# A graph transformer layer on one core: both ends of the kernel rewritten (first weights and tables, last ranks and outputs)

## The diff under test

It leaves the loop over the edges as it is and rewrites what lies before and after it.

First stage: the weights' second half is loaded from ACT's queue, x blocks 1 to 4 from SP's; the attention vectors come as one row each, and PE spreads them over the partitions by a product of a row of ones (`a_spread`). DVE waits for fewer constants and makes `iotap` and `tri` late. Blocks 1 and 2 are normed ahead of 3 and 4. PE runs 12 products of `ident` with itself ahead of `project(0)`. DVE's edge tables are cut into four pieces. The two small tables no longer go through main memory: DVE casts them to floats (`mf`) and PE turns them into PSUM by four products. The 16-bit cast moves to POOL, the table of node numbers is made by five iotas between POOL's zeroing. The edge lists of the first four groups are loaded between the stores of rows: source nodes after blocks 2 to 5, weights and destinations after 8 to 11, spread destinations after 17 to 20. POOL waits for the source nodes alone (`s_src`). The first two key chunks are taken early.

Last stage: denominators for the first five blocks first. Blocks 0 and 1 are done singly, blocks 2 to 4 with a reciprocal root by Newton steps on DVE. PE runs 24 products of `ident` with itself ahead of `turn_tokens(0)`. Blocks 5 to 9 and 10 to 24 have a root each. ACT takes a turned block between the two halves of the Gelu. The weights are turned one block later (`WT_AT = 8`), and ranks start as soon as they are spread. The last four outputs are written from PSUM, where PE adds b2 by a product.

```diff
-                for kc in range(KC):
-                    sp.dma_start(wbig[:, kc, 0:HF]...).then_inc(S["w_loaded"], 16)
+                load_weights(sp, 0)
                 for which, array in enumerate((gas_in, gad_in)):
-                    sp.dma_start(avec[:, which, :], array...to_broadcast([P, HF]))
+                    sp.dma_start(avec[:, which, :], array...)
...
-                    sp.dma_start(meta_d[:, :], mm[:, :]).then_inc(S["tables_stored"], 16)
-                    sp.dma_start(low_d[:, :], dn[:, 6:7]).then_inc(S["tables_stored"], 16)
...
                 for t in range(NB):
                     store_rows(t)
+                    if SRC_AT <= t < SRC_AT + LISTS:
+                        columns_of(t - SRC_AT, t - SRC_AT, False, ((srcr, src_in),))
+                    if LISTS_AT <= t < LISTS_AT + LISTS:
+                        columns_of(t - LISTS_AT, t - LISTS_AT, False, ((wtr, ew_in), (dcr, dst_in)))
...
+                    if t == CASTS_AT:
+                        store_casts()
+                    if DST_AT <= t < DST_AT + LISTS:
+                        destinations(t - DST_AT, t - DST_AT)
...
-            gp.tensor_tensor(iotab, iota..., blkbase..., ALU.add)
             for t in range(NB):
                 gp.wait_ge(S["xn_ready"], t + 1)
                 gp.memset(acc[:, t, :], 0.0).then_inc(S["acc_zeroed"], 1)
+                if t == 2 * BODY - 2:
+                    gp.wait_ge(S["dst_loaded"], 48)
+                    gp.tensor_copy(du[:, :], dl[:, :]).then_inc(S["table_cast"], 1)
+                if t % BODY == BODY - 1:
+                    lo = (t + 1 - BODY) * P
+                    gp.iota(wide[:, lo:lo + BODY * P], [[1, BODY * P]], base=lo, ...)
...
+            pe.wait_ge(S["a_loaded"], 32)
+            pe.matmul(ps[:, 4, 0:2 * HF], ones[:, :], avec..., start=True, stop=True).then_inc(S["a_spread"], 1)
             for t in range(NB):
+                if t == 1:
+                    for _ in range(WARM_AT_START):
+                        pe.matmul(ps[:, 5, 0:P], ident[:, :], ident[:, :], start=True, stop=True)
+                    project(0)
...
+                if t == RANGES_AT:
+                    pe.wait_ge(S["table_floats"], 2)
+                    for c in range(3):
+                        pe.matmul(ps[0:1, 4, c * NG:(c + 1) * NG], mf[:, c:c + 1], ident[0:NG, 0:NG], ...)
+                    pe.matmul(ps[:, 4, 3 * NG:4 * NG], mf[:, 3:4].to_broadcast([NG, P]), ...)
...
             expand(0)
+            keys(2)
             expand(1)
...
+                if t >= DIRECT + 3:
+                    pe.wait_ge(S["direct_out"], t - DIRECT - 2)
+                elif t >= 3:
                     pe.wait_ge(S["y_taken"], t - 2)
+                if t >= DIRECT:
+                    pe.matmul(ps[:, 4 + t % 3, 0:D], ones[:, :], b2b[0:1, :], start=True, stop=False)
...
+            for _ in range(WARM):
+                pe.matmul(ps[:, 5, 0:P], ident[:, :], ident[:, :], start=True, stop=True)
             turn_tokens(0)
...
             dve.wait_ge(S["final_factors"], 1)
+            denominators(0, BODY, 0)
+            for k, (base, n) in enumerate(ROOTED):        # ((0, 1), (1, 1))
                 add_graph(base, n)
+                invert(base, n, DEVIATIONS + 1 + k)
+                norm_tokens(base)
+            add_graph(*STEPPED)                           # (2, 3)
+            invert_by_steps(*STEPPED, 0)
+            for t in range(2, BODY):
+                norm_tokens(t)
+            denominators(BODY, NB - BODY, 4)
+            add_graph(BODY, BODY)
+            for t in range(BODY):
+                weigh_tokens(t)
+            invert(BODY, BODY, DEVIATIONS + 1 + len(ROOTED))
...
+            for i in range(2, NB // BODY):
                 add_graph(i * BODY, BODY)
+                for _ in range(2 if i == 2 else 1):
+                    take_output(taken)
...
+            invert(2 * BODY, NB - 2 * BODY, DEVIATIONS + 2 + len(ROOTED))
+            for t in range(2 * BODY, NB):
                 norm_tokens(t)
                 weigh_tokens(t)
...
+                if t >= WT_AT + 1:
+                    if t == WT_AT + 1:
+                        dve.wait_ge(S["weights_spread"], 16)
+                    for _ in range(min(2, NB - ranked)):
+                        rank_tokens(ranked)
                 if t < DIRECT:
                     take_output(t)
                 else:
                     write_output(t)
-                if t == WT_AT + 1:
-                    dve.wait_ge(S["weights_spread"], 16)
...
```

More of the change, by code:

```diff
@@ L200, in gps_layer @@
         s_list = [sem(f"s_list{i}") for i in range(LISTS)]
+        s_src = [sem(f"s_src{i}") for i in range(LISTS)]
         s_g = [sem(f"gathered{i}") for i in range(RING)]
@@ L463, in _ @@
                 m.then_inc(S["xn_turned"], 1)
-                if t:
+                if t >= 2:
                     project(t - 1)
+                if t == RANGES_AT:
+                    pe.wait_ge(S["table_floats"], 2)
+                    for c in range(3):
+                        pe.matmul(ps[0:1, 4, c * NG:(c + 1) * NG], mf[:, c:c + 1], ident[0:NG, 0:NG], start=True, stop=True)
+                    pe.matmul(ps[:, 4, 3 * NG:4 * NG], mf[:, 3:4].to_broadcast([NG, P]), ident[0:NG, 0:NG], start=True, stop=True).then_inc(S["ranges_turned"], 1)
             project(NB - 1)
-            keys(0)
-            keys(1)
-            pe.wait_ge(S["ranges_loaded"], 32)
+            for c in range(2):
+                keys(c)
+            pe.wait_ge(S["ranges_ready"], 1)
             pe.wait_ge(S["attn_dst_split"], 1)
@@ L534, in _ @@
             expand(0)
+            keys(2)
             expand(1)
-            for c in range(2, CHUNKS):
+            for c in range(3, CHUNKS):
                 keys(c)
@@ L849, in _ @@
             m.then_inc(S["w_a_ready"], 1)
-            invert(1, BODY - 1, 2)
-            for t in range(1, BODY):
+            dve.wait_ge(s_x[1], 16)
+            statistics(1, 2, 1)
+            invert(1, 2, 2)
+            for t in range(1, 3):
+                normed(t).then_inc(S["xn_ready"], 1)
+            dve.wait_ge(S["mean_var_ready"], 3)
+            statistics(3, BODY - 3, 3)
+            invert(3, BODY - 3, 3)
+            for t in range(3, BODY):
                 normed(t).then_inc(S["xn_ready"], 1)
@@ L898, in _ @@
                     normed(t + BODY).then_inc(S["xn_ready"], 1)
+                if t == 2 * BODY:
+                    dve.wait_ge(S["constants_ready"], 13)
+                    dve.tensor_copy(iotap, iota[:, :]).then_inc(S["iota_taken"], 1)
+                    dve.tensor_scalar(tri[:, :], iota[:, :], part[:, 0:1], None, ALU.is_lt)
             dve.wait_ge(S["attn_dst_taken"], NB)
@@ L924, in columns @@
                 if q == 0:
[L925 removed]
+                    dve.reg_add(lists, lists, 16 * 3)
                 dve.wait_ge(s_list[q], lists)
@@ new lines, in _ @@
+            invert(BODY, BODY, DEVIATIONS + 1 + len(ROOTED))
+            for t in range(BODY, 2 * BODY):
+                norm_tokens(t)
+            for i in range(2, NB // BODY):
+                add_graph(i * BODY, BODY)
+                for _ in range(2 if i == 2 else 1):
+                    take_output(taken)
+                    taken += 1
+            for t in range(BODY, 2 * BODY):
+                weigh_tokens(t)
+            invert(2 * BODY, NB - 2 * BODY, DEVIATIONS + 2 + len(ROOTED))
@@ L1168, in _ @@
+            for t in range(2 * BODY, NB):
                 norm_tokens(t)
-                weigh_tokens(t - BODY)
-                if t % 4 == 3:
-                    take_output(t // 4 - 1)
-            for t in range(NB - BODY, NB):
                 weigh_tokens(t)
-            taken = NB // 4 - 1
+                if t % 5 == 3:
+                    take_output(taken)
+                    taken += 1
             def rank_tokens(t):
```

291 lines of the change are left out of this document (159 added, 132 removed).

## The program it belongs to

```python
xn = _layernorm(x)                                   # x: 3125 nodes x 256
h = einsum('ni,hio->hno', xn, W)                     # 4 heads x 64
e = leaky(a_src.h[src] + a_dst.h[dst]) * edge_weight # 50000 edges, sorted by dst
alpha = exp(e - max(e)) / (segment_sum(exp(...)) + 1e-10)
graph = segment_sum(h[src] * alpha, dst)
q, k, v = split(xn @ W_qkv); k = softmax(k over nodes)
mix = ((k^T v)^T q * scale) @ W_out + b_out
x1 = x + graph + mix
xn2 = _layernorm(x1)
weights = xn2 @ wr + br                              # one number per node
top = the first 1561 of top_k(weights, 1562)         # 3125 nodes, half of them less one
y = (gelu(xn2 @ w1 + b1) @ w2 + b2) * weights        # 256 -> 1024 -> 256, kept where in top
out = x1 + xn2 + y
```

## The kernel as it stood

| what | us |
| --- | --- |
| median of 3 runs (783.83 to 785.42) | 785.09 |
| the profiled execution's own time | 783.45 |
| its span, first to last instruction | 781.6 |
| mean granted TensorE clock, of full speed | 0.864 |

### One profiled run, no edit

The page is one execution under the profiler, slowest core; times in us unless marked ns, Lnnn a source line. Parts: engine busy times, 40 slices in busy tenths (PEclk is TensorE's granted clock), DMA queues, the critical chain, the costliest instruction groups (busy, mean ns, idle before and its releaser), DMA issues.

```text
span 781.6 us, 12836 instructions
## 1 busy us (share of the span) xinstructions
PE 622.1 (80%) x3279; PEld 509.8 (65%) x3280; DVE 534.2 (68%) x1295; ACT 182.9 (23%) x651; POOL 452.8 (58%) x511
## 2 busy tenths in 40 slices
PE   2786676777777777889878978887759999999995
PEld 2653455655566656667656665665648899999994
DVE  8724665666566656566757766676769982999994
ACT  2542110112121211111211211212224433333231
POOL 4217677777677777667777777677701350434314
PEclk9997888888878887797978987977779999999998
DMA  8268455554455555444544555455400002010100
GB/s 228 80 129 251 112 133 131 137 135 135 124 134 135 135 130 131 114 127 132 131 125 128 142 133 129 111 138 132 111 8 1 1 1 85 28 35 28 34 15 30
DMA packets 61659, 81.61 MB, mean 104 GB/s; under 512 B 30893, under 2 KB 42299, under 8 KB 61469
## 3 DMA queue, kind: packets, MB, share of 16 engines
q0 software_dynamic: 18816, 52.21, 24.8%
q1 hardware_dynamic: 41597, 27.41, 13.7%
q10 hardware_dynamic: 1184, 1.18, 0.5%
HBM read 74.11 MB, written 6.64 MB: 103 GB/s over the span
## 4 chain that ended last, share of the span: by engine, by line
POOL 26%; DVE 26%; issue 19%; PE 18%; DMA 5%; DVEq 2%; ACT 2%; SPq 1%; ACTq 0%; POOLq 0%
POOL G L398 25%; DVE xnT L1182 6%; DVE xnT L1185 5%; PE ps L506 5%; DMA G<-htab,srcr 3%; PE ps L636 3%; PE ps L623 2%; PE ps L441 2%; PE ps L584 2%; DVE msg L966 2%; DVE stats L821 1%; DVE G L1127 1%; PE ps L454 1%; DVE x L1131 1%; DVEq L246 1%
## 5 line engine op out<-in xcount | busy, mean ns | idle before, releaser
L398 POOL DMA_INDIRECT G<-htab,srcr x392 | 374.3, 955 | 145.1 <-issue 133.3
L506 PE MATMUL ps<-msg,oh 128*128 128x260 f32 x784 | 225.2, 451 | 23.0 <-DVE msg L966 17.5
L506 PEld LDWEIGHTS ps<-msg,oh 128*128 128x128 f32 x784 | 178.3, 232 | 62.3 <-issue 27.1
L966 DVE TENSOR_TENSOR msg<-G,ps 128x1024 f32<-128x1024 f32 x98 | 115.3, 1218 | 25.8 <-ACT ps L742 25.1
L741 ACT ACTIVATE msg<-et,negR 128x32 f32<-128x32 f32 x49 | 15.8, 322 | 364.2 <-DVE rj L961 363.6
L623 PEld LDWEIGHTS ps<-xnT,w 128*128 128x128 f32 x800 | 95.3, 196 | 3.9 <-issue 1.8
L623 PE MATMUL ps<-xnT,w 128*128 128x128 f32 x800 | 95.8, 279 | 2.1 <-ACT wide L802 1.6
L636 PE MATMUL ps<-w,wide 128*128 128x256 f32 x400 | 90.7, 380 | 2.5 <-DVE acc L1151 2.5
L636 PEld LDWEIGHTS ps<-w,wide 128*128 128x128 f32 x400 | 74.1, 190 | 12.3 <-issue 3.3
L416 POOL TENSOR_SCALAR G<-acc,mw 128x256 f32<-128x256 f32 x23 | 21.2, 923 | 94.4 <-DVE mw L1190 34.7
L482 PE MATMUL ps<-ad,ohT 128*128 x584 | 44.5, 207 | 25.8 <-DVE ohT L935 13.5
(11 more groups left out here) (154 smaller groups left out, 703.5 us busy)
## 6 DMA issues: line engine op xcount, KB each, us to landing
dstb<-dstu_d SPq DMA_DIRECT2D x49, 256.0 KB
G<-htab,srcr POOLq DMA_INDIRECT x392
htab<-hst SPq DMA_DIRECT2D x25, 130.0 KB, 2.4
out<-G SPq DMA_DIRECT2D x24, 128.0 KB, 1.7
w<-in_L_ffn_w SPq DMA_DIRECT2D x4, 512.0 KB
kT<-w_d SPq DMA_DIRECT2D x1, 1600.0 KB, 6.4
x<-in_x SPq DMA_DIRECT2D x2, 640.0 KB, 9.5
srcr<-in_src SPq DMA_DIRECT2D x48, 4.0 KB
```

The lines of the kernel that those rows point to most:

```text
L398: gp.indirect_dma_start(G[:, q % RING, k, :], None, htab, bass.IndirectOffsetOnAxis(ap=srcr[:, q, k:k + 1], axis=0)).then_inc(s_g[q % RING ...
L506: m = pe.matmul(sums_of(p), oh[:, p, k, :], msg[:, k, :], start=(k == 0), stop=(k == TILES - 1))
L966: dve.tensor_tensor(msg[:, tiles, 0:HF].rearrange("p k (h o) -> p k h o", h=HEADS), G[:, q % RING, tiles, 0:HF].rearrange("p k (h o) -> p ...
```

## On the chip

New time over old: 0.9857, so faster.

The changed kernel takes 772.59 us (median of 4 runs, 771.79 to 773.33), the kernel before in the same session 784.46 (4 runs, 781.0 to 785.42). The ratio is 0.9857, 95% interval 0.9829 to 0.9885: faster by 1.2 to 1.7%. The profiled execution took 772.65, its span is 770.8, against 783.45 and 781.6. So 10.8 us were gained in the profiled executions (11.9 by the medians) where the prediction's sum says 17.1. 768 was forecast; 772.59 lies outside the forecast's own range (765 to 771) and inside the wider one that takes in the rivals (763.5 to 774). The sum's two halves came out very differently. Of all executions reported here one is left out of every comparison, a slow one of e9 (951.51 us, at a granted clock of 0.55).

The account below looks back on a forecast made before the run. POOL's gather pace bounds the edge stage, so first-stage savings count in full: 11.0 us there plus 6.1 in the last stage make 17.1, from 783.45 to 766.3 profiled, 768 us as median; range 765 to 771, with rivals 763.5 to 774.

Parts of the forecast that it names:

- What bounds the kernel: Edge stage: POOL's gathers, 1.25 us each, set the pace, so whatever the first stage saves counts in full.
- The spread product: First stage: PE's 512-column product spreading the attention rows takes 1.7 us, to 6.7; weights with their products at 9.4.
- The ring's stop: First stage: the 2.4 us stop of ACT and PE behind a store goes with the two table stores and reloads.
- The cast on POOL: First stage: 1024 elements take 2.7 us, and DVE waits behind it: 1.3 on the path, between 0 and 3.
- the 12 idle products: First stage, ahead of project(0): 4.6 us to 11.3, on the path, since project(0) could have started at 9.4.
- fifteen pairs of norm and weight: Last stage, DVE: run at POOL's beat (0.90 + 0.23), done at 647.3, before PE finishes down(7) at 648.1.
- which is all that the end sees: Last stage: ranks start 3.1 us earlier and set the end, with the last rank at 765.9.
- The b2 products: End of the last stage: PE adding b2 by product for the last outputs costs 0.35 us in a block.
- the 24 idle products: Ahead of the last stage's turn(0): run at the fast rate, so up(0) takes 3.8 us, not 6.16.
- (a): Rival: idle products run at half rate, the last stage's to 588, turn of block 0 5.3 late; about 773; chance 0.13.
- (b): Rival: ring's stop kept and POOL blocks DVE in full, so the first stage gives 6; 773; chance 0.13.
- (e): Rival: 13 short-packet loads or stores before stores of rows each cost 2.4 us, 31 in all; 799; chance 0.04.

Follow-up runs that it names:

- e9: e1 with b2 by products and DVE's write for outputs 23 and 24 only; 764.34 us, ratio 0.9779 to the kernel before.
- e10: e1 with the attention rows spread to all partitions by their transfer instead of the product; 769.70 us, ratio 0.9848 to the kernel before.
- e7: e1 without the 12 idle products ahead of project(0); 764.93 us, ratio 0.9796 to the kernel before.
- e1: Changed kernel, but DVE weighs a block five norms after its norm, as the kernel before did; 764.94 us, ratio 0.9779 to the kernel before.
- e2: Changed kernel, but POOL adds blocks 10 to 24 only when DVE has normed all; 765.74 us, ratio 0.9786 to the kernel before.
- e5: e1 with b2 by products for output 24 only; 765.32 us, ratio 0.9799 to the kernel before.
- e6: e1 without the 24 idle products ahead of the last stage; 767.85 us, ratio 0.9832 to the kernel before.
- e8: e1 with ACT's root instead of DVE's Newton steps for blocks 2 to 4 of the last stage; 770.42 us, ratio 0.9865 to the kernel before.
- e3: Changed kernel with the weights turned after block 9 instead of block 8; 770.78 us, ratio 0.9859 to the kernel before.
- e11: Changed kernel without the 24 idle products ahead of the last stage; 776.14 us, ratio 0.9915 to the kernel before.
- e12: First stage of the kernel before with the last stage of the changed kernel; 783.47 us, ratio 1.0018 to the kernel before.

## Looking back

### Why the prediction came out as it did

**What bounds the kernel** held. The loop's pace is POOL's, and what the first stage saved arrived in full: 9.7 us at the first gather, 12.6 at the 17th (68.47, without the stall that before had there, as forecast), 11.6 at the last sums.

**First stage: forecast 11.0, measured 12.6** (12.0 to 13.7, if the traces of the experiments with this first stage are taken in). The spread product, 1.7 expected, took 2.04; the weights were complete at 8.8 (9.4 expected), since the attention rows had landed at 4.16, not 5.0. e10 prices this step at 4.2. The turn of block 7 came at 21.46 (22.1). The ring's stop shrank to about 0.3 (none expected), though the stores took longer to land, 3.4 us in the median instead of 2.4, the longest 5.5: over the 5 that the prediction set as a sign, and without harm. Two terms were wrong. The cast on POOL took 1.03 us, not 2.7, and the norm beside it 0.61, so the 1.3 us on the path were not there: DVE's lead covered it. And the 12 idle products were put "on the path"; e7 shows that they are not, since DVE's norm of block 5 is later than either order of PE. They took 4.75 us (4.6 expected). The 4.5 us of work until rows turn fast are in before those from the turn at 14.52 to the project at 19.38, which takes 1.11, where the one at 17.19 takes 1.97.

**Last stage: forecast 6.1 shorter, measured 0.8 longer.** The prediction's step that failed is the duration of the fifteen pairs of norm and weight: "fifteen pairs of norm and weight at POOL's beat (0.90 + 0.23) 647.3", against PE at 648.1. That beat is before's, where the weight belongs to a block normed five earlier. There the norm pays for POOL (0.81, weight 0.47). In the new order the weight has to wait for its own norm, so it starts within 0.05 us of POOL's add, and pays: 0.40 + 1.05, a beat of 1.42 instead of 1.13. Fifteen pairs took 21.3 us, and with three takes between them 22.4 instead of 17.3 (630.0 to 647.3); the takes, about 0.3 each, the prediction had left out at this place. The margin was 0.8. DVE was 5.5 us late, and PE then lost 2.0 more at the lower rate (granted clock 0.50 of 641.2 to 645.5, 1.00 from there to 650.6). e1 and e2 take the collision away in two ways and give both back: the last stage is 7.5 and 7.8 us shorter than after's. The prediction looked for DVE waiting beside POOL in the first stage, where it cost nothing on the path (a norm of 0.61 beside the cast), and priced this pair from a row of another order.

**The end.** "Ranks ... which is all that the end sees" was wrong as well: with one write instead of POOL's pairs DVE had slack, and PE was last. The b2 products are 0.62, and the down product behind them is 3.65 instead of 3.46, so 0.81 per block and 3.2 in four, where 0.35 was taken. After the repair this hardly matters: e5 and e9 show ranks and POOL right behind PE. With e1 the last stage from last sums to the end of the span is 198.4, 6.6 shorter than before, close to the 6.1 of the sum. That agreement is partly luck. In e1 the last rank ends 187.6 after the last sums, 1.7 earlier than the sum has it (765.9 - 576.6 = 189.3), and `down(24)` doesn't wait for a write: the end is PE's, with the dearer b2 products, and not the ranks'.

**The terms that held:** the 24 idle products off the path (5.62 us, gain 2.3 by e6's trace), `up(0)` at 3.84, `up(1)` at once, the Newton steps hidden (e8: 5.05 without them). That `up(0)` would take 3.8 at this place no row of before shows; the runs do, with 3.84 behind the 24 idle products (after) and 6.19 without them (e6). **The rivals:** the time is that of (a) and (b), 773, but by neither: the 24 idle products ran at the full rate (granted clock 1.00), the stop was nearly gone (0.3 us). (By its own terms (a) comes to 773.8.) The stores' longer landing cost 0.3, not the 31 of (e). That the number fell within the wider range is luck: the first stage gave 1.6 more than expected, and a collision that the prediction didn't foresee stayed within bounds made for other mishaps.

The repaired kernel e1 is the version to keep: 2.2% under before, and 0.8% under after by the ratios (0.9779 against 0.9857).

### What to carry to other kernels

A duration taken from a busy engine belongs to its order of work. When an edit changes what starts together with what, ask for each pair of DVE and POOL instructions which of the two pays, and price both cases. A margin of 0.8 us under a sum of fifteen such pairs is no margin. And where PE has to wait for a late engine, count more than the delay: here 5.5 us of waiting were followed by 2.0 more at the lower granted clock (0.76 of 641.0 to 650.5).

### What the runs showed of the hardware

- POOL's add beside DVE's weight is on record in three ways. The add starts 0.47 us before the weight (631.10 and 631.57 in e1): the weight takes 0.71 and ends 0.28 after the add. The add is recorded 0.04 to 0.05 after the weight (619.10 and 619.15 in after, and all fifteen pairs there): the weight takes 1.05 and again ends 0.28 after the add, which takes 0.72. The add is recorded 0.16 after it (616.24 and 616.40 in e1): the weight keeps its 0.47, the add takes 0.90, and the next norm, which starts under the add, takes 0.81 instead of 0.41. In the first and the third case the operation whose record starts second is the one that lasts longer (0.71 against 0.47, 0.90 against 0.72). In the second it is DVE's, although its record starts first. What happens between 0.05 and 0.16 no run shows.
- PE came out of each of these standstills in the last stage at the lower rate: 5.5 us and then 5.75 for an `up` of 3.73 (after), 3.2 and then 5.31 for a `down` of 3.72 (e3), 4.2 and then 5.47 (e8), 4.8 and then 6.42 (e11), 5.2 and then 6.10 (e12). The granted clock of 641.0 to 650.5 in after is 0.76, of e1's whole last stage 1.00.
- POOL's cast of 49x1024 elements took 1.03 us, its iota of 128x640 0.66: 1.0 ns for each element of a row, where its 256-element `tensor_tensor` takes 2.8 to 3.5 (0.72 to 0.90 us).
